# Layer 0's spectral units: GpSimd makes B's two products first, and the table's half is negated a unit sooner

### What is the reference?

```python
def _L0_conv_ref(x_ri, Wf, bf, Wi, bi, Wd, bd, A..., B...):      # x_ri = _gn(x), (16, 128, 128, 128)
    forget_gate = sigmoid(x_ri @ Wf + bf + 2.0)
    input_gate = sigmoid(x_ri @ Wi + bi)
    delta = softplus(x_ri @ Wd + bd) * 0.1
    ...
    Bx_r = Br * x_r - Bi_ * x_i
    Bx_i = Br * x_i + Bi_ * x_r
    inp_r = delta[..., :c] * input_gate[..., :c] * Bx_r
    inp_i = delta[..., c:] * input_gate[..., c:] * Bx_i
    def step(h_state, _):
        h_r, h_i = h_state
        Ah_r = Ar * h_r - Ai * h_i
        Ah_i = Ar * h_i + Ai * h_r
        return ((fg_r * Ah_r + inp_r, fg_i * Ah_i + inp_i), None)
    (h_r, h_i), _ = lax.scan(step, h0, None, length=16)
    return concatenate([h_r, h_i], -1)

x = x + _L0_conv_ref(_gn(x), ...)
x = x + _L1_conv_ref(_gn(x), ..., 8)
```

### Which lines change?

GpSimd's two products m1 and m2 move from the end of its unit to its head. Their waits go with them: m1 waits for the load of the table itself, for `xnT` and for the sum of the unit before, and m2 alone waits for the negated half, which `fa` waited for until now. The negation of a table is issued in the first unit of the table before, not in its last. The load that overwrites a table waits for `fb`, now the last operation of a unit.

```diff
-P_STEPS = "fa p nt d fb m1 m2".split()
+P_STEPS = "m1 m2 fa p nt d fb".split()
...
             def load_tab(j):
                 if j >= 2:
-                    sp.wait_ge(p_done, pn((j - 1) * B - 1, "m2"))
+                    sp.wait_ge(p_done, pn((j - 1) * B - 1, "fb"))
                 load_tables(sp, s, tabs, btabs, j, t_in)
...
                 if u + 2 < UNITS:
                     normalise(u + 2)
-                if u % B == B - 1 and u + 1 < UNITS:
-                    negate((u + 1) // B)
+                if u % B == 0 and u + B < UNITS:
+                    negate(u // B + 1)
...
+                if u % B == 0:
+                    g.wait_ge(t_in[u // B % 2], (u // B // 2 + 1) * 16 * T_LOADS)
+                g.wait_ge(xn_done, u + 1)
+                after(g, bx_done, u)
+                g.tensor_tensor(m1[:, :], flat(xnT[par][:, :, :]), bt[:, 0, :], ALU.mult).then_inc(p_done, 1)
                 g.wait_ge(neg_done, u // B + 1)
+                g.tensor_tensor(m2[:, :], flat(xnT[par][:, :, :]), bt[:, 1, :], ALU.mult).then_inc(p_done, 1)
                 g.wait_ge(fi_done, 2 * u + 2)
                 after(g, v_done, vn(u - 2, "n2"))
                 g.tensor_tensor(w2c(fa[par][:, :]), f, pair(tables[:, 0, :]), ALU.mult).then_inc(p_done, 1)
...
                 g.tensor_tensor(w2c(fb[par][:, :]), f, pair(tables[:, 1, :]), ALU.mult).then_inc(p_done, 1)
-                g.wait_ge(xn_done, u + 1)
-                after(g, bx_done, u)
-                for name, m, i in (("m1", m1, 0), ("m2", m2, 1)):
-                    g.tensor_tensor(m[:, :], flat(xnT[par][:, :, :]), bt[:, i, :], ALU.mult).then_inc(p_done, 1)
```

### Where does the old version spend its time?

The page is one execution under the profiler, slowest core; times in us unless marked ns, Lnnn a source line. Parts: engine busy times, 40 slices in busy tenths (PEclk is TensorE's granted clock), DMA queues, the critical chain, the costliest instruction groups (busy, mean ns, idle before and its releaser), DMA issues. The chain is left out here.

```text
span 1317.2 us, 12831 instructions; the slowest of 8 cores (1295.7 to 1317.2 us)
## 1 busy us (share of the span) xinstructions
PE 978.1 (74%) x4424; PEld 678.9 (52%) x4424; DVE 946.2 (72%) x1166; ACT 855.8 (65%) x994; POOL 710.3 (54%) x451
## 2 busy tenths in 40 slices
PE   2865045887877878788888788515988889969996
PEld 2633034665656656565666566312443333439996
DVE  1678927888988889888899888814667658973332
ACT  0667753677666776667767666312766778877885
POOL 0256745876567765577656686103344444518454
PEclk9867576899998888888889889757979999989999
DMA  5768890326253262532625332069999998717778
GB/s 160 260 240 292 315 280 27 113 79 187 75 160 119 73 187 73 162 120 74 185 88 147 120 91 81 32 188 234 231 205 235 237 218 196 177 55 257 232 217 282
DMA packets 128367, 220.76 MB, mean 168 GB/s; under 512 B 4996, under 2 KB 98206, under 8 KB 120350
## 3 DMA queue, kind: packets, MB, share of 16 engines
q1 hardware_dynamic: 128302, 219.94, 59.5%
HBM read 147.83 MB, written 72.09 MB: 167 GB/s over the span
## 5 line engine op out<-in xcount | busy, mean ns | idle before, releaser
L1078 PE MATMUL pC<-xn,tp 112*128 112x512 f32 x512 | 240.5, 626 | 30.8 <-DMA tp<-in_taps 27.6
L1284 POOL TENSOR_SCALAR xn<-xg,rstd_x,nmr_x 112x1024 f32<-112x1024 f32 (+1 forms) x128 | 121.9, 972 | 211.1 <-PE pC L1078 103.2
L885 POOL TENSOR_TENSOR fa<-fi,stage 128x1024 f32<-128x1024 f32 x32 | 77.4, 2419 | 223.7 <-ACT stage L706 196.8
L1078 PEld LDWEIGHTS pC<-xn,tp 112*128 112x128 f32 x512 | 99.4, 200 | 160.3 <-issue 116.6
L895 POOL TENSOR_TENSOR m<-xnT,stage 128x1024 f32<-128x1024 f32 x64 | 155.5, 2453 | 0.0
L633 PE MATMUL pV<-kept,m 128*128 128x128 f32 x512 | 88.2, 345 | 79.1 <-POOL m L895 68.5
L618 PE MATMUL pZ<-first,xnT 128*128 128x256 f32 x512 | 145.5, 411 | 0.0
L726 ACT ACTIVATE ot<-pZ 128x1024 f32<-128x1024 f32 x32 | 63.0, 1970 | 100.0 <-PE pZ L633 97.4
L633 PEld LDWEIGHTS pV<-kept,m 128*128 128x128 f32 x512 | 79.8, 182 | 89.1 <-POOL m L895 74.9
L618 PEld LDWEIGHTS pZ<-first,xnT 128*128 128x128 f32 x512 | 107.2, 209 | 26.9 <-issue 3.6
L1384 ACT ACTIVATE hT<-dT,bias_o,scale_o 64x512 f32<-64x512 f32 x128 | 100.0, 781 | 29.5 <-PE dT L1357 27.7
(11 more groups left out here) (153 smaller groups left out, 2371.8 us busy)
## 6 DMA issues: line engine op xcount, KB each, us to landing
xg<-x SPq DMA_DIRECT2D x32, 896.0 KB, 11.5
stage<-in_x SPq DMA_DIRECT2D x8, 2048.0 KB, 11.0
stage<-in_x SPq DMA_DIRECT2D x16, 1024.0 KB, 6.8
stage<-btabs SPq DMA_DIRECT2D x64, 256.0 KB, 6.7
x<-ot SPq DMA_DIRECT2D x8, 2048.0 KB
x1t<-x1n SPq DMA_DIRECT2D x16, 1024.0 KB, 6.6
out_y<-x1t SPq DMA_DIRECT2D x16, 1024.0 KB, 8.7
xs<-x SPq DMA_DIRECT2D x29, 512.0 KB, 8.5
```

The costliest lines, as they stand in the source:

```text
L885: g.tensor_tensor(w2c(fa[par][:, :]), f, pair(tables[:, 0, :]), ALU.mult).then_inc(p_done, 1)
L1078: last = pe.matmul(pC[c % NPS][:, :], tp[g % NTP][:, cc, dist, :], xn[g % 2][:, cc, :, :, dist:dist + K], start=dist == 0, stop=dist == 1)
L1284: p.tensor_scalar(view(dst[:, 0, 0, b, to:to + 1], [B * (K + 1), BLK], [BLK * B * (K + 1), CG], [1, k1 - k0]), src[:, :, b, :, k0:k1], rst ...
```

### How long did it take before?

| | |
|---|---|
| device time, median of 3 | 1323.33 us (1321.02 to 1334.59) |
| the profiled execution | 1319.03 us, span 1317.2 us |
| spans of the cores | 1295.7 to 1317.2 us |
| busy over the span | PE 74%, VectorE (DVE) 72%, ScalarE (ACT) 65%, GpSimd (POOL) 54% |
| layer 0's units | from about 175 us to 840 us of the span |
| GpSimd idle before line 885 | 223.7 us, of it 196.8 us released by ScalarE's line 706 |
| DVE idle before line 824 (`v`) | 52.2 us, released by PE's line 633 |

### What happened to the run time?

The edit cost 3.6% of the run time.

The changed kernel takes 1369.74 us (1368.1 to 1378.12), against 1322.17 us before: ratio 1.0358, interval 1.0274 to 1.0441, 47.6 us slower. The cores of the profiled execution span 1348.9 to 1366.6 us, those of before 1295.7 to 1317.2 us, so every core is slower.

A forecast was written before the change was run, and what follows sets the result against it. VectorE was taken to set the pace of layer 0: 20.8 - 1.65 - 1.3 + 3.7 = 21.5 us a unit, 0.7 us more, about 20 us over 31 units, giving 1343 us, range 1288 to 1369.

The forecast's parts named there:

- e4: Layer 0, VectorE's operation at line 836, both inputs in SBUF: held by GpSimd about 0.6 us in every unit.
- the holds: Layer 0, VectorE lines 821, 831, 836: waiting for GpSimd's running operation costs 3.7 us in every unit, against 1.3 before.
- which operation pays: Layer 0, lines 821, 831, 836: m1, m2 and fa hold them about 2.0, 1.1 and 0.6 us.
- the wait before `v`: Layer 0, VectorE's wait for B's sum in every second unit: 51.3 us over 31 units, 1.65 us a unit, goes.
- the sum: Layer 0, one unit: 20.8 - 1.65 - 1.3 + 3.7 = 21.5 us, 0.7 us more.
- the wait before nT: Layer 0, VectorE before line 818: the prediction made no claim and gave it no term.
- The way to the other side: Layer 0: the three operations lose only 1.3 us a unit, 1.65 us is all gain, 1272 us; faster by over 1%: 0.30.

### Why was the prediction right in its direction and wrong in its size?

The main cause of the 47 us is shown: GpSimd's m1 and m2, moved to the head of its unit and freed from the wait for the negation, run beside VectorE's three operations that take both inputs from SBUF (called c1M, c1N and e4), and VectorE is held until GpSimd's running operation ends. These holds rose from 1.30 to 4.02 us a unit, 84 us over the 31 units between the first and the last `v`. With one input of each moved to PSUM and the order of operations kept, the changed kernel fell from 1369.7 to 1276.0 us; with the operands kept and GpSimd's start put behind the last of the three, it fell to 1243.0 us. Against the 84 us stand 43 us of the wait that the change was made for (before VectorE's `v`), and a third wait of VectorE, before its operation nT, added 10 us. In the profiled executions that is 51 us over the 31 units; the first `v` comes 3.5 us sooner, and 1.9 us more lie behind the last.

**Right: the holds and their direction.** The prediction said that GpSimd would run back to back beside the three operations in every unit, and put the cost at 3.7 us a unit. It measured 4.02 us. The Trainium skill (GPSIMD Engine Reference, Specifications) says that GpSimd shares its SBUF interfaces with VectorE, with contention for VectorE instructions that have two SBUF inputs; the trace agrees, with c1N at 2738 ns from two SBUF inputs and 681 ns with one in PSUM.

**Mis-sized inside that term: which operation pays.** The prediction gave 2.0, 1.1 and 0.6 us to c1M, c1N and e4. They paid 0.93, 2.05 and 1.04 us: in 16 of 31 units c1M slips in just ahead of m1 and is free, and c1N then comes behind the start of a 2.4 us operation and waits for most of it. This adds 0.32 us a unit, 10 us in all.

**Right in kind, too large in size: the wait before `v`.** The prediction had it vanish, and it did. But of the 51.3 us that it divided by 31 units, 8.26 us came once, in the first unit; in the ring it was 1.39 us a unit that went and not 1.65, 8 us less in all. (The 20.8 us that it took for a unit are 20.43 us from `v` to `v`; this drops out of the difference.)

**The step that failed: the sum left out the wait before nT.** It does not name this wait, 0.70 us a unit before, and so took it as unchanged. The wait rose to 1.03 us, 10 us over 31 units. nT waits for a square of ScalarE, which stands behind ScalarE's gates, and those wait for PE's products (the matmuls from which the gates are made). With VectorE held early in the unit, PE idles longer before these products: 115.9 us in all, where it was 41.6 us. In many units the granted clock then falls to half, and the gates come late. In the trace after, the windows of one unit (the first two cover PE's idle time and the start of the products; columns: length, then busy us and count of PE, PEld, DVE, ACT, POOL, then PE's granted clock):

```profile
632.00:634.00 2.00, 0.00 (x0) 0.00 (x0) 1.93 (x3) 1.97 (x3) 2.00 (x3) 1.00 0.42 168
634.00:637.00 3.00, 1.73 (x5) 1.27 (x6) 2.97 (x3) 0.65 (x1) 2.13 (x1) 0.76 1.01 329
637.00:639.00 2.00, 2.00 (x6) 1.50 (x5) 1.90 (x3) 0.00 (x0) 0.00 (x0) 0.50 1.04 264
```

At 0.50 PE is at 1.2 GHz of 2.4, and nT of that unit waited 1.38 us (642.48 us). In the next two units the products ran at full clock, and nT did not wait (663.80 and 684.3 us):

```profile
658.00:662.50 4.50, 4.45 (x20) 3.36 (x20) 4.40 (x4) 2.37 (x3) 0.00 (x0) 1.00 0.95 266
678.60:683.10 4.50, 4.46 (x20) 3.31 (x20) 4.40 (x4) 2.09 (x2) 0.83 (x1) 1.00 1.02 285
```

It is so in all 30 units behind the first that have products ahead of them: in 26 the mean clock over the products was 0.62 to 0.74 and nT waited 0.53 to 2.07 us, in 4 it was 1.00 and nT did not wait. The products' 256-column matmuls took 474 ns in the mean, 409 ns before. The Trainium skill (TensorE: Matmul & The Clock Gate, Part 1: The HAM clock gate) has the clock at 1.2 GHz after idling and at 2.4 GHz when busy; the trace agrees as far as idle time stands before the low clock here, but one unit idled 3.80 us before the products and ran them at full clock.

So the sum was 0.32 us short in the holds, 0.32 us in the wait before nT and 0.26 us in the wait before `v`. By its own terms it comes to 0.75 us a unit, 23 us; with these three it is 1.65 us, 51 us. The range ended at 1369 us and the time is 1369.7 us, just beyond it.

**The way to the other side was real, but in half of the change.** The prediction's counter-case kept the holds at 1.3 us a unit and ended at 1272 us. With the negation moved alone and GpSimd's old order kept, the holds were 1.19 us, VectorE no longer waited for `v` (0.03 us), and the kernel took 1255.1 us: fa, then at the head, waits for the gates and so starts behind c1M. The wait before nT fell there as well, from 0.70 to 0.08 us, which is 19 us, and PE's clock stood at 0.98 over the stretch from 200 to 760 us, against 0.88 in the changed kernel. The new order with the old negation took 1323.2 us, no change: the wait before `v` went and the holds grew by as much. The loss needs both halves.

**What stays open.** The wait before nT isn't a consequence of the holds alone: without any holds, with the inputs in PSUM, the changed kernel had 1.53 us of it a unit and gave back only 94 of 125 us. It goes with PE's clock, there over PE's sums: in three units that ran them at full clock nT waited 0.16 or 0.17 us and a unit took 17.3 us, in the 25 behind them the clock was low, nT waited 1.56 us or more and a unit took 19.3 us. What isn't shown is why the clock falls in one unit and not in another with the same idle time (2.67 us before the products at 658.0 us, at full clock, and 2.69 us before those at 723.1 us, at 0.72); no run here kept the clock full through a whole ring without holds.

### What carries over to other kernels?

Before GpSimd is moved or freed from a wait, list the operations of VectorE with both inputs in SBUF and see which GpSimd operation will run when each is reached; in a steady ring the same collision comes back in every turn. If VectorE sets the pace and GpSimd has idle time, a wait that starts GpSimd behind those operations can be worth more than the wait that was to be taken away (1369.7 to 1243.0 us here, where the wait was 43 us), and so can an operand in PSUM (1369.7 to 1276.0 us). Before a total of waits is divided by the number of turns of a ring, take out those that come once, at its start. Split a change of two parts into its parts: here one alone gave 67 us, the other nothing, and both together lost 47 us.

### What did the runs show of the hardware that was not expected?

- The hold goes both ways. A GpSimd operation behind which VectorE gets its turn runs longer: m2 took 2.80 us at 645.63 us where 2.35 us is usual, and with the negation alone p and nt took 1.74 and 1.73 us at 571.40 and 573.09 us, where they take 1.28 us without a collision. That is about 0.45 us each, close to the 0.55 us by which VectorE's operation outlasts GpSimd's.
- The price of a hold depends on tenths of a microsecond. With the new order alone c1M started 0.01 us behind m1 (571.51 us) and took 2.88 us, and a unit later 0.30 us ahead of m1 (595.38 us) and took 0.68 us. Late in a GpSimd operation the price is small: c1N, reached 0.76 us before the end of fa, took 1.30 us with the negation alone.
- One kernel can run its ring at two paces in one execution. With GpSimd started behind e4, the mean clock over PE's sums was 0.67 to 0.81 in each unit from 251 to 484 us, nT waited 1.24 to 1.81 us and a unit took 19.4 us in the mean; from 519 us on the sums ran at full clock, nT hardly waited (0.02 to 0.05 us) and came every 17.89 us (572.26 and 590.15 us). With the negation alone it came every 17.95 us (566.56 and 584.51 us).
